# Last stage of a graph network: node tiles and slot groups in one mixed order

## The edit

Tiles and slot groups are put into one order: from tile 5 on, a slot group follows every second tile, and the last two groups come at the end. The loads run six items ahead into eight `z_h` buffers, and a tile's load waits only for the ReLU of seven items before it and earlier. `x` and the result of a tile share a ring of 12 buffers, and a group's result stays in its own place in `x0`, so neither waits for a store or a scatter. The products go to eight PSUM banks instead of four. The batch norm and ReLU of the slot groups move from ScalarE to VectorE, in two instructions. SyncE counts each tile's store once it has landed (`tiles_in`); the tile of each group's last `dst` is worked out in an earlier stage (`upto`), and GpSimd starts a group's scatters once that many tiles are in.

```diff
+        ZH, ZX, ZR = 8, 12, 4
+        z_h = ring(x1, 12160, GRP, 4) + ring(x1, 0, GRP, 4)
+        z_x = ring(x1, 14208, QC, 3) + ring(x1, 2048, QC, 9)
+        z_r = ring(x1, 5504, GRP, ZR)
+        upto = x1[0:1, 18462:18462 + GROUPS].bitcast(I32)
...
-        final = [("node", i) for i in range(TILES)] + [("slot", i) for i in range(GROUPS)]
+        final = []
+        for i in range(TILES):
+            final.append(("node", i))
+            if i >= 5 and i % 2 == 1 and (i - 5) // 2 < GROUPS:
+                final.append(("slot", (i - 5) // 2))
+        final += [("slot", g) for g in range((TILES - 5 + 1) // 2, GROUPS)]
+        final_at = {it: m for m, it in enumerate(final)}
...
+        def relus(m):
+            return len([x for x in final[:m] if x[0] == "node"]), len([x for x in final[:m] if x[0] == "slot"])
...
+                        D(upto, t["dst"][GRP:EP + 1:GRP].rearrange("(o g) -> o g", o=1), allow_slow_non_contiguous=True).then_inc(S["upto_ld"], 16)
...
             def z_load(m):
                 kind, i = final[m]
-                if m >= 4:
-                    sp.wait_ge(S["z_relu"], at("z_relu", m - 3))
+                if m >= ZH:
+                    nodes, slots_ = relus(m - ZH + 1)
+                    sp.wait_ge(S["z_relu"], at("z_relu", nodes))
+                    if slots_ > 0:
+                        sp.wait_ge(S["z_rs"], slots_)
                 if kind == "node":
-                    if i >= 4:
-                        sp.wait_ge(S["z_out"], at("z_out", i - 3))
-                    D(z_h[m % 4][0:C, :], hTn_d[:, i * GRP:(i + 1) * GRP]).then_inc(S[zld[m % 4]], 16)
-                    D(v3(z_x[m % 4]), node_rows(x3_tab, i)).then_inc(S[zld[m % 4]], 16)
+                    D(z_h[m % ZH][0:C, :], hTn_d[:, i * GRP:(i + 1) * GRP]).then_inc(S[zld[m % ZH]], 16)
+                    D(v3(z_x[i % ZX]), node_rows(x3_tab, i)).then_inc(S[zld[m % ZH]], 16)
...
+            def z_landed(m):
+                kind, i = final[m]
+                if kind == "node":
+                    sp.wait_ge(S[z_st[i % 4]], at(z_st[i % 4], 16 * (i // 4 + 1)))
+                    sp.sem_inc(S["tiles_in"], 1)
-            for m in range(4):
+            for m in range(3):
                 z_load(m)
-            for s in range(len(final) + 3):
-                if s >= 3:
-                    z_store(s - 3)
-                if s >= 1 and s + 3 < len(final):
-                    z_load(s + 3)
-            landed(sp, z_st, TILES)
+            landed(sp, hT_st, GROUPS)
+            for m in range(3, 6):
+                z_load(m)
+            for s in range(len(final) + 6):
+                if 0 <= s - 6 < len(final):
+                    z_landed(s - 6)
+                if s + 6 < len(final):
+                    z_load(s + 6)
+                if 0 <= s - 3 < len(final):
+                    z_store(s - 3)
...
-            landed(pl, z_st, TILES)
-            for m, (kind, g) in enumerate(final):
-                if kind == "slot":
-                    pl.wait_ge(S["z_out"], at("z_out", m + 1))
-                    for q in range(Q):
-                        col = g * Q + q
-                        pl.indirect_dma_start(t["out"], ..., z_s[g % R][:, q * C:(q + 1) * C], ...)
+            pl.wait_ge(S["upto_known"], 1)
+            need = [pl.value_load(upto[0:1, g:g + 1], min_val=1, max_val=TILES) for g in range(GROUPS)]
+            for g in range(GROUPS):
+                pl.wait_ge(S["z_out"], at("z_out", final_at["slot", g] + 1))
+                pl.wait_ge(S["tiles_in"], need[g])
+                for q in range(Q):
+                    col = g * Q + q
+                    pl.indirect_dma_start(t["out"], ..., state_q(g, q), ...)
             landed(pl, put, GROUPS, 16 * Q)
...
 # TensorE, z_mix
-                if m >= 4:
-                    pe.wait_ge(S["z_sum"], m - 3)
+                if m >= 8:
+                    pe.wait_ge(S["z_sum"], m - 7)
...
 # VectorE
+            def z_relu(m):
+                kind, i = final[m]
+                if kind == "node":
+                    return
+                dve.wait_ge(S[zld[m % ZH]], at(zld[m % ZH], z_loaded(m)))
+                if m >= ZR:
+                    dve.wait_ge(S["z_mixed"], at("z_mixed", m - ZR + 1))
+                r = z_r[m % ZR][0:C, :]
+                ch.step(TS(r, z_h[m % ZH][0:C, :], bn[:, 8:9], bn[:, 9:10], ALU.mult, ALU.add))
+                TS(r, r, 0.0, None, ALU.max).then_inc(S["z_rs"], 1)
...
             def z_out(m):
...
-                if kind == "node":
-                    slot_free(dve, z_st, i)
-                else:
-                    slot_free(dve, put, i, 16 * Q)
-                dst, y = (z_o[i % 4], z_x[m % 4]) if kind == "node" else (z_s[i % R], state(i))
-                TT(v3(dst), v3(y), spread(s_[:, 8:12]), ALU.mult).then_inc(S["z_out"], 1)
+                y = z_x[i % ZX] if kind == "node" else state(i)
+                TT(v3(y), v3(y), spread(s_[:, 8:12]), ALU.mult).then_inc(S["z_out"], 1)
-            for m in range(len(final) + 2):
+            for m in range(len(final) + 3):
                 if m < len(final):
-                    z_add(m)
-                if m >= 2:
-                    z_out(m - 2)
+                    z_relu(m)
+                if 0 <= m - 1 < len(final):
+                    z_add(m - 1)
+                if m >= 3:
+                    z_out(m - 3)
```

More of the change, by code:

```diff
@@ L289, in build @@
                     o_ld o_x2 o_t0 o_c0 o_m0 o_l0 o_e0 o_t1 o_c1 o_m1 o_l1 o_e1 o_cen o_sq o_x3 o_t2 o_c2 o_a01 o_e01 o_a23 o_e23
-                    o_top o_exp o_h o_t3 o_hT os_m0 os_m1 os_x3 os_xd os_h negated""".split():
+                    o_top o_exp o_h o_t3 o_hT os_m0 os_m1 os_x3 os_xd os_h negated
+                    upto_ld upto_known z_rs tiles_in""".split():
             S[n] = sem(n)
@@ L385, in build @@
                       (("zed", GROUPS), ("l_m", GROUPS), ("m_mm", GROUPS), ("f_mixed", GROUPS), ("z_mixed", BOTH)),
-                      (("w1d", BOTH), ("l_e", GROUPS), ("m_ev", GROUPS), ("f_out", GROUPS), ("z_relu", BOTH)),
+                      (("w1d", BOTH), ("l_e", GROUPS), ("m_ev", GROUPS), ("f_out", GROUPS), ("z_relu", TILES)),
                       (("ycd", BOTH), ("m_leaky", 2 * GROUPS), ("h_mixed", GROUPS)),
@@ L403, in build @@
         hT_st = all_go_on("hT_st", x1st[0:2], uses(TILES, 3))
-        zld = all_go_on("zld", bld[0:4], uses(HOPS * GROUPS, 5))
+        zld = all_go_on("zld", bld + nld, lambda j: uses(HOPS * GROUPS, 5)(j) if j < 5 else uses(3 * GROUPS, 3)(j - 5))
         frd = all_go_on("frd", f_st, uses(GROUPS, 3))
@@ L408, in build @@
         block = ctx.enter_context(nc.Block())
-        final = [("node", i) for i in range(TILES)] + [("slot", i) for i in range(GROUPS)]
+        final = []
[5 more added lines that the diff above has]
+        final_at = {it: m for m, it in enumerate(final)}
+        assert len(final) == TILES + GROUPS
         def z_loaded(m):
-            return sum(32 if final[x][0] == "node" else 16 for x in range(m % 4, m + 1, 4))
+            return sum(32 if final[x][0] == "node" else 16 for x in range(m % ZH, m + 1, ZH))
+        def relus(m):
+            return len([x for x in final[:m] if x[0] == "node"]), len([x for x in final[:m] if x[0] == "slot"])
         def x_loaded(m):
@@ L743, in _ @@
             sp.wait_ge(S["os_h"], 16 * TILES)
-            landed(sp, hT_st, GROUPS)
             def z_load(m):
                 kind, i = final[m]
-                if m >= 4:
-                    sp.wait_ge(S["z_relu"], at("z_relu", m - 3))
+                if m >= ZH:
[3 more added lines that the diff above has]
+                        sp.wait_ge(S["z_rs"], slots_)
                 if kind == "node":
-                    if i >= 4:
-                        sp.wait_ge(S["z_out"], at("z_out", i - 3))
-                    D(z_h[m % 4][0:C, :], hTn_d[:, i * GRP:(i + 1) * GRP]).then_inc(S[zld[m % 4]], 16)
-                    D(v3(z_x[m % 4]), node_rows(x3_tab, i)).then_inc(S[zld[m % 4]], 16)
+                    D(z_h[m % ZH][0:C, :], hTn_d[:, i * GRP:(i + 1) * GRP]).then_inc(S[zld[m % ZH]], 16)
+                    D(v3(z_x[i % ZX]), node_rows(x3_tab, i)).then_inc(S[zld[m % ZH]], 16)
                 else:
-                    D(z_h[m % 4][0:C, :], hTs_d[:, i * GRP:(i + 1) * GRP]).then_inc(S[zld[m % 4]], 16)
+                    D(z_h[m % ZH][0:C, :], hTs_d[:, i * GRP:(i + 1) * GRP]).then_inc(S[zld[m % ZH]], 16)
             def z_store(m):
@@ L761, in z_store @@
                     sp.wait_ge(S["z_out"], at("z_out", m + 1))
-                    D(node_rows(t["out"], i), v3(z_o[i % 4])).then_inc(S[z_st[i % 4]], 16)
-            for m in range(4):
-                z_load(m)
-            for s in range(len(final) + 3):
-                if s >= 3:
+                    D(node_rows(t["out"], i), v3(z_x[i % ZX])).then_inc(S[z_st[i % 4]], 16)
+            def z_landed(m):
[4 more added lines that the diff above has]
+            for m in range(3):
+                z_load(m)
```

(75 more changed lines are left out.)

## The computation

```python
def _L3_gnn_ref(x, edge_index, ...):
    ...                                        # three Chebyshev filters, softmax, fusion
    h = fused @ fus_w + fus_b
    mean = jnp.mean(h, axis=0)
    var = jnp.mean((h - mean) ** 2, axis=0)
    h = (h - mean) * jax.lax.rsqrt(var + BN_EPS) * bn_gamma + bn_beta
    return jax.nn.relu(h)
x = _layernorm(x + _L0_gnn_ref(x, ...), axis=-1)
x = _layernorm(x + _L1_gnn_ref(x, ...), axis=-1)
x = _layernorm(x + _L2_gnn_ref(x, ...), axis=-1)
x = _layernorm(x + _L3_gnn_ref(x, ...), axis=-1)
```

## The kernel as it stood

| what | value |
|---|---|
| time, median of 3 runs | 7752.73 us (7732.61 to 7759.28) |
| the profiled execution's own time | 7730.04 us |
| its span in the profile | 7728.3 us |
| busy share of the span: PE, DVE, ACT, POOL | 64%, 55%, 40%, 60% |
| last four of the page's 40 slices: POOL | 1027 |
| last four slices: PEclk | 6555 |
| last four slices: GB/s | 159 158 134 52 |

### Profiler output for the unedited kernel

How to read it: one execution, slowest core, us unless ns; L and a number is a source line. 1 busy time by engine, 2 the same in 40 slices (tenths; PEclk the granted TensorE clock), 3 DMA queues, 4 the chain that set the end, 5 groups by cost and what they waited for, 6 DMA issues and landing times.

```text
span 7728.3 us, 88317 instructions
## 1 busy us (share of the span) xinstructions
PE 4929.2 (64%) x24060; PEld 4030.6 (52%) x24060; DVE 4249.6 (55%) x8612; ACT 3058.1 (40%) x10993; POOL 4673.5 (60%) x4718
## 2 busy tenths in 40 slices
PE   4899886666666666666666633478654257887552
PEld 2687634555555555555555522366433247886452
DVE  4544487676667666666766644454433443375331
ACT  1443323454445444545544422452344001134562
POOL 7243377777777777777777777767531675461027
PEclk7876696666656666666666655578755557676555
DMA  3742245555555555555555544455422456675441
GB/s 102 217 123 78 69 121 131 143 153 144 144 143 154 141 144 144 152 143 143 153 143 141 140 114 110 118 143 149 117 80 74 135 160 193 185 221 159 158 134 52
DMA packets 862680, 1056.15 MB, mean 137 GB/s; under 512 B 334282, under 2 KB 691926, under 8 KB 862097
## 3 DMA queue, kind: packets, MB, share of 16 engines
q1 hardware_dynamic: 711666, 821.68, 33.1%
q0 software_dynamic: 150528, 228.82, 15.4%
HBM read 598.71 MB, written 454.11 MB: 136 GB/s over the span
## 4 chain that ended last, share of the span: by engine, by line
POOL 42%; issue 17%; PE 9%; DMA 8%; DVE 4%; ACT 4%; SPq 1%; DVEq 0%; POOLq 0%; ACTq 0%
POOL G L789 40%; PE ps L1238 3%; POOL out L852 2%; DMA x<-x_tab 2%; DMA xT_d<-W 2%; PE ps L1275 1%; DMA x<-u1T_d 1%; DMA r_tab<-W 1%; ACT spare L1526 1%; ACT W L1535 1%; ACT spare L1519 1%; PE ps L1012 1%; PE ps L999 1%; ACT x L1596 1%; DMA G<-hop_tab,dst_i 1%
## 5 line engine op out<-in xcount | busy, mean ns | idle before, releaser
L971 PE MATMUL ps<-ident,G 128*96 128x128 f32 x3724 | 886.8, 381 | 1773.7 <-DMA G<-hop_tab,dst_i 803.7
L789 POOL DMA_INDIRECT G<-hop_tab,hop_i x1568 | 1559.8, 995 | 631.5 <-issue 475.0
L789 POOL DMA_INDIRECT G<-hop_tab,dst_i x1568 | 1554.9, 992 | 569.4 <-issue 490.0
L971 PEld LDWEIGHTS ps<-ident,G 128*96 128x96 f32 x3724 | 546.6, 171 | 1970.0 <-DMA G<-hop_tab,dst_i 890.7
L1793 DVE TENSOR_TENSOR_SCAN sc<-keep,sc,ps 96x512 f32<-96x512 uint8 (+1 forms) x985 | 1194.9, 1213 | 639.9 <-issue 413.9
L1342 ACT ACTIVATE x<-x,w_hop 128x96 f32<-128x96 f32 x2940 | 860.4, 362 | 1302.1 <-DVE x L1812 1300.4
L980 PE MATMUL ps<-ident,sc 96*128 96x96 f32 x3920 | 729.0, 327 | 98.6 <-DVE sc L1793 86.9
L980 PEld LDWEIGHTS ps<-ident,sc 96*128 96x128 f32 x3920 | 631.4, 202 | 169.4 <-issue 136.4
L999 PE MATMUL ps<-ident,x 128*96 128x128 f32 x1960 | 451.2, 389 | 243.5 <-ACT W L1502 217.6
L789 POOL DMA_INDIRECT G<-q_tab,src_i x392 | 407.0, 1038 | 314.3 <-PE ps L971 134.8
L789 POOL DMA_INDIRECT G<-m_tab,hop_i x392 | 373.0, 952 | 353.0 <-PE ps L1176 179.1
(11 more groups left out here) (284 smaller groups left out, 9930.7 us busy)
## 6 DMA issues: line engine op xcount, KB each, us to landing
hop_tab<-x SPq DMA_DIRECT2D x867, 192.0 KB, 2.6
x<-b_tab SPq DMA_DIRECT2D x784, 192.0 KB, 3.3
m_tab<-x SPq DMA_DIRECT2D x196, 192.0 KB
x<-in_x SPq DMA_DIRECT2D x148, 192.0 KB, 3.9
x<-diss_d SPq DMA_DIRECT2D x147, 192.0 KB, 3.3
G<-hop_tab,hop_i POOLq DMA_INDIRECT x1568, 2.9
G<-hop_tab,dst_i POOLq DMA_INDIRECT x1568, 3.2
aug<-x SPq DMA_DIRECT2D x98, 196.0 KB, 3.2
```

What stands on the lines that cost most here:

```text
L789: pl.indirect_dma_start(out, None, table, bass.IndirectOffsetOnAxis(ap=idx[:, col:col + 1], axis=0)).then_inc(S[s], 16)
L971: ins = TP(pin_of(m, qs)[0:C, blk(q)], G[:, g % R, q * C:(q + 1) * C], ident[:, :])
```

## On the chip

The edit saved 4.0% of the run time.

The kernel with the change takes 7431.87 us (median of 4 runs, 7416.18 to 7463.01); before, in the same comparison, 7756.0 us (7732.61 to 7779.3). The ratio is 0.9599, 95% interval 0.9568 to 0.9630: 4% faster. The profiled execution took 7441.8 us, its span is 7440.1 us.

The account below looks back on a forecast made before the run. The last stage was taken as load-waiting tiles, then GpSimd-bound scatters; overlapped, 49 periods of 6.2 us (304 us) plus about 20 us replace 632 us. Gaining 308 us from 7753 gives 7445 us, range 7405 to 7515 us.

Parts of the forecast that it names:

- The tiles were a loop of loads, not a busy engine: Last stage's 98 tiles: 3.79 us each because loads wait for results, no engine above 60% busy, DMA at 0.49.
- The groups were GpSimd's 1.31 us a scatter: Last stage's second part: GpSimd bounds it, 196 scatters starting over 255 us, 1.31 us each, 5.2 us a group.
- The loop of two tiles and a group: Mixed order of the last stage: one period of three items taken as 6.2 us, 49 periods making 304 us.
- 5.6 us of ScalarE's work: Mixed loop, per period: two tiles at 2.09 us plus 1.38 us for a group without its ReLU.
- 6.3 us of TensorE's: Mixed loop, per period: upper bound for TensorE, from 2.09 us an item at the start of the old slot groups.
- 5.2 us of GpSimd's: Mixed loop, per period: GpSimd's scatters for one group, at 1.31 us a scatter.
- 5.0 us of the DMA's: Mixed loop, per period: eight pieces of 197 KB, 1.57 MB, at full share, scaled from 0.49 for 154 GB/s.
- the 0.6 us: Mixed loop: allowance from ScalarE's 5.6 to 6.2 us, for four units so close disturbing each other.
- ScalarE's relief: Mixed loop: without the group's ReLU, ScalarE needs only 1.38 us for a group instead of 2.09 us.
- The end: After the mixed loop: about 20 us for the last groups' scatters and their landing.
- The sum: Last stage: falls from 632 to about 324 us, a gain of 308 us.
- The way to slower: Last stage: SyncE's landing waits and colliding scatters keep parts in series, scatters adding 65 us: 7815 us; chance of slower 0.02.

## Looking back

### Why the prediction was right

The forecast was 7445 us with a range of 7405 to 7515 us; measured were 7431.87 us.

**The main cause.** The old stage, 630 us in the profile, was two limits in series: tiles paced by loads that waited for results, then scatters paced by GpSimd. The change takes away the first and hides the second, and needs both halves for it. With everything but the mixed order (all tiles first, then all groups) the stage took 475 us, 155 us less. With everything but the deep loads (mixed order, loads four deep and tied to results, as before) it took 541 us, 89 us less. Together it takes 327 us, 303 us less, which is 59 us more than the two gains added up: either half alone leaves the other limit standing. Each half was run once; their times, 7591.97 and 7657.1 us, lie well outside the range of the kernel after (7416 to 7463 us) and of the kernel before (7712 to 7779 us).

**The tiles were a loop of loads, not a busy engine: right.** The forecast read this from 3.79 us a tile with no engine above 60% busy and the DMA at 0.49. The waits of the kernel before say the same (us in total, times, longest; the second is SyncE's wait for a tile's result ahead of a load, during the tiles):

```profile
ACT x L1596 <- DMA x<-x_tab: 150.6, 92, 3.9
```
```profile
SPq L752 <- DVE x L2254: 228.6, 92, 7.9
```

With the deep loads and the order as before a tile took 2.08 us and ScalarE was 98.5% busy; with the old loads in the new order ScalarE waited 232.5 us for loads.

**The groups were GpSimd's 1.31 us a scatter: right.** As long as the scatters stood behind the tiles, they took 256 us (tiles first), and 251 us from the first to the last start when each waited for the last tile. In the changed kernel they are spread over 301 us beside the tiles.

**The loop of two tiles and a group, forecast at 6.2 us: 6.20 us in the mean, 6.26 us most often; in part luck.** The forecast took 5.6 us of ScalarE's work, at most 6.3 us of TensorE's, 5.2 us of GpSimd's and 5.0 us of the DMA's for one period, and added 0.6 us because four units so close disturb each other. The bounds held: TensorE needs 5.44 us for three items at the same granted clock of 0.50, since the 2.09 us an item that it showed before was ScalarE's pace, and the DMA used 0.84 x 6.20 = 5.2 us and didn't limit, since with all tiles first it ran at 0.91 while ScalarE kept 2.08 us a tile. But the 0.6 us had no mechanism behind it, and VectorE wasn't among the four units. What sets the period is a chain over two engines: 3.75 us of TensorE on a group and a tile, then 2.51 us of VectorE, which comes to the next group's ReLU only behind its work on that tile and an earlier item. TensorE waits for it 0.53 to 0.83 us a period, 35.4 us in all, and ScalarE, 94% busy, isn't on the chain. The scatters lengthen VectorE's part: with every scatter held back until the last tile, the loop ran at 5.96 us. That the allowance and this chain come to the same figure is luck.

**Moving the ReLU of the groups to VectorE brought nothing that can be measured.** The forecast counted ScalarE's relief (5.6 instead of 6.3 us a period) and then lost it again in the 0.6 us. With the groups' ReLU put back on ScalarE the kernel took 7440.96 us, ratio to before 0.9623 (0.9595 to 0.9650) against 0.9599 (0.9568 to 0.9630), and its loop 6.29 us at 98.5% of ScalarE. Two different limits, ScalarE there and the chain of TensorE and VectorE here, lie 0.09 us apart.

**The end, forecast at 20 us: 26 us**, from the last group's ReLU at 7414.1 us to 7440.1 us: the results of the last three groups, then their twelve scatters from 7420.3 us on at 1.29 us each, and the landing of the last.

**The sum**: forecast 304 + 20 = 324 us for the stage, measured 301 + 26 = 327 us. The gain by medians, 324 us, differs from the 303 us of the stage in the two profiles, and these two executions are only 288 us apart as a whole. What comes before the stage varies by as much: its first ReLU started at 7086.4 us, 7113.2 us and 7127.8 us in profiles of three kernels that are the same up to there. So the stage is the closer test of the forecast, which had 308 us for it.

**The way to slower didn't happen.** It had SyncE's wait for each landed tile put loads and scatters in series. That wait was 8.9 us in the whole stage, and the median scatter took 982 ns, against 983 ns before. Scatters did land later beside the loads, 3.9 instead of 2.2 us after their issue in the median, but up to its last scatter GpSimd waited for a landing only 0.3 us.

### What to carry to other kernels

Where a stage has two parts with different limits, price each part's limit first (here a loop of loads at 3.79 us a tile and a GpSimd queue at 1.31 us a scatter), and then add up what each engine needs for one period of the mixed order. The largest sum, 5.6 us on ScalarE here, is a lower bound; the measured 6.20 us came from a chain that crosses two engines (TensorE, then VectorE's work in its program order, then TensorE again), which no sum of one engine shows. So follow such a chain once around the loop as well. Loosening the loads and mixing the order brought 155 and 89 us one by one and 303 us together, so a trial of one alone undervalues the change. Work moved from the busiest engine to another helps only if it doesn't arrive there late: ScalarE's saving came back as TensorE's wait for VectorE. Whether VectorE issuing the group's ReLU earlier in its order would bring the saving out was not run.

### What the runs showed of the hardware

**Scatters from GpSimd lengthen some VectorE instructions.** The two ReLU instructions of the kernel after, with scatters beside them (ns min/median/max); with every scatter held back until the last tile their medians were 536 and 422 ns:

```profile
L2287 DVE TENSOR_SCALAR x<-x x49: 535/718/721, 7124.7 to 7414.1; 96x512 f32<-96x512 f32 x49
```
```profile
L2288 DVE TENSOR_SCALAR x<-x x49: 422/477/619, 7125.3 to 7414.6; 96x512 f32<-96x512 f32 x49
```

The medians grow by 182 and 55 ns. In the mean the two grow from 535 to 641 ns and from 423 to 509 ns, 0.19 us together, most of the 0.23 us that the loop lost. Within the kernel after, a period in which they keep their short times has the short wait of TensorE too:

```profile
7273.01 0.54 DVE L2287 TENSOR_SCALAR x<-x 96x512 f32<-96x512 f32 x1
7273.58 0.42 DVE L2288 TENSOR_SCALAR x<-x 96x512 f32<-96x512 f32 x1
```
```profile
7274.06 5.44 PE L1305 MATMUL ps<-pmat,x 96*128 96x96 f32 x24 [0.54 <-DVE x L2288]
```

The Trainium skill, "SBUF — State Buffer", section "Who interferes with whom", has VectorE's tensor_scalar, in a mode that uses two ports, contend with GpSimd for a shared pair, one of them blocked for the other's whole instruction. The trace agrees that these instructions suffer, but not that they wait for the whole of the scatter as it is recorded. These are two scatters of the kernel after:

```profile
7260.03 0.98 POOL L878 DMA_INDIRECT out<-x  x1 [0.31 <-issue]
```
```profile
7273.40 1.00 POOL L878 DMA_INDIRECT out<-x  x1 [0.30 <-issue]
```

The first ended at 7261.01 us. A ReLU instruction that started beside it at 7260.55 us took 0.72 us; blocked until then and run in its 0.54 us, it would have ended at 7261.55 us and not at 7261.27 us. The second covers the whole instruction at 7273.58 us, which took its 0.42 us. No run here shows in which mode they ran, or whether the scatter's instruction or the transfers that it starts delay them.

**The DMA at 0.91 of its share and 286 GB/s kept up** with 2.08 us a tile when all tiles came first, though the loads were only six tiles ahead.

**TensorE's granted clock stayed at 0.50**, the 1.2 GHz level, through windows in which its records covered 48.2 of 50 us (all tiles first, 7150 to 7300 us); in an earlier stage of the kernel after (6900 to 6950 us), with 40.58 of 50 us, it was 0.94. The records overstate how busy TensorE is: paced by ScalarE, 192 matmuls filled 48.2 us, 2.01 us for eight; in the kernel after, eight took 1.81 us at the same clock.
